# Two modulation columns first, and each head's weight products inside the groups of rope queries

## The edit

The weights' stage as a block of its own is gone. One block, `stage_front`, does both works: the modulation vectors sa and ca are made first, directly in column form, by 32 products with four columns each; then x of batch 0 is normed and turned. Each of the first three batches takes five heads, one in its latent products and one in each of its four groups of queries: the head's transposes stand between the group's two halves, its products behind the second. The heads' results take the PSUM space of the second query buffer, so the queries of these three batches have one PSUM buffer; the last batch, with no heads, alternates two as before. The other four modulation vectors are made behind the queries in four groups of batches 0 and 1. The heads' operands have two buffers for four. The loads for attention's first heads are issued at the start of the last batch, once all heads' stores have landed; SyncE issues every transfer of the block. Loops are written out.

```diff
--- before.py
+++ after.py
@@ stage_weights (removed; it ran as a block of its own, with everything below in it) @@
-                def body(j, mod, more):
-                    for u in range(NI):
-                        h = j * NI + u
-                        if more:
-                            sp.wait_ge(mm, h + 1)
-                            sp.sem_inc(step_s, 1)
-                            load(h + NI, u)
...
-                def body(j, mod, more):
-                    for u in range(NI):
-                        h = j * NI + u
-                        if more or u < NI - 1:
-                            if mod or (j == MJ and not u):
-                                pe.wait_ge(mod_ev, h + 1)
-                            transposes(h + 1, j + (u + 1) // NI, (u + 1) % NI)
-                        pe.wait_ge(ev_q, h + 1)
-                        pe.wait_ge(ev_k, h + 1)
-                        pe.wait_ge(lo_w, h * 2 + 2)
-                        for c in range(DC):
-                            nc.tensor.matmul(pw[:, u % 2, c * P:(c + 1) * P], wqT[:, u % 2, c * P:(c + 1) * P],
-                                             kvT[:, u % 2, 0:P], start=True, stop=True)
-                        nc.tensor.matmul(pm[:, u % 2], kvT[:, u % 2, P:2 * P], wo[:, u], start=True, stop=True).then_inc(mm, 1)
-                        if mod:
-                            v = j * (NI // 2) + u // 2
-                            pe.wait_ge(wm_in[u // 2], j * 16 + 16)
-                            for c in range(DC):
-                                w = wm[:, bass.ds(v, 1), c, (u % 2) * HD:(u % 2 + 1) * HD].rearrange("p a n -> p (a n)")
-                                m = nc.tensor.matmul(pk[0:B, u % 2, KVD:KVD + HD], csT[:, c], w, start=c == 0, stop=c == DC - 1)
-                            m.then_inc(mod_mm, 1)
...
@@ new @@
+class Weights:
+    def __init__(self, K, ctx):
         sb = lambda n, s, d: K.sb(n, s, d, ctx)
+        self.hl = sb("w_hl", [P, 2, 2, D], F32R)
+        self.ml = sb("w_ml", [P, 2, 2, D], F32R)
+        self.hT1 = sb("w_hT1", [P, DC, 2, S], F32R)
+        self.wq = sb("w_wq", [P, 2, DC, P], F32)
+        self.wo = sb("w_wo", [P, 2, D], F32)
+        self.wkv = sb("w_wkv", [P, 2, KVD], F32)
+        self.wqT = sb("w_wqT", [P, D], F32)
+        self.kvT = sb("w_kvT", [P, KVD], F32)
+        self.wm = sb("w_wm", [P, 2, DC, D], F32)
+        self.mrow = sb("w_mrow", [B, 2, D], F32)
+        self.msgn = sb("w_msgn", [B, D], F32)
+        self.csT = sb("w_csT", [P, DC, B], F32)
+def stage_front(K, N, X, A, W, modcol):
...
+    FEW = B - 1
+    assert NG == TB == DC == 4 and ROPE + ROPE == P and 1 + FEW * (NG + 1) == H
+
+    head_l = lambda b: 1 + b * (NG + 1)
+    head_g = lambda b, g: head_l(b) + 1 + g
+    MODS = {(0, 1): 2, (0, 3): 3, (1, 1): 4, (1, 3): 5}
+    CHUNKS = {0: [0], 1: [1], 2: [2, 3], 3: []}
...
+        pw, pm = pq[:, 1, 0], pq[:, 1, 1]
+        pr = pc[0:B, 1]
...
@@ sync @@
+                def head(h):
+                    u = h % 2
+                    if h + 2 < H:
+                        sp.wait_ge(mm, h + 1)
+                        load(h + 2)
+                    sp.wait_ge(s_lo, 2 * h + 2)
+                    sp.dma_start(K.wqk_d[h:h + 1].rearrange("a p s c n -> p (a s) (c n)"),
+                                 W.hl[:, u].bitcast(F32)).then_inc(out_s[u], 16)
+                    sp.dma_start(K.mhl_d[h // 2, :, u], W.ml[:, u].bitcast(F32)).then_inc(out_s[u], 16)
...
+                sp.wait_ge(col_mm, 1)
+                load_mod(2)
+                load_mod(3)
+                head(0)
+                for b in range(FEW):
+                    if b + 2 < B:
+                        sp.wait_ge(x_t, b * DC + DC)
+                        load_x(b + 2)
+                    store_h(b)
+                    if b:
+                        store_q(b - 1, NG - 1)
+                    head(head_l(b))
+                    for g in range(NG):
+                        if g:
+                            store_q(b, g - 1)
+                        if g == 1:
                             store_k(b)
+                        elif g == 2:
                             store_c(b)
+                        head(head_g(b, g))
+                        if (b, g) in MODS:
+                            v = MODS[b, g]
+                            if v + 2 < VECS:
+                                sp.wait_ge(mod_mm, v - 1)
+                                load_mod(v + 2)
+                            store_mod(v)
+                b = FEW
+                for u in range(2):
+                    sp.wait_ge(out_s[u], 32 * (H // 2))
+                    sp.wait_ge(mod_out[u], 16 * (len(MODS) // 2))
+                sp.wait_ge(out_h[0], 32)
+                sp.wait_ge(out_k, 2 * KST)
+                sp.wait_ge(out_c, 32)
+                sp.dma_start(A.hT[:, 0].rearrange("p c s n -> p (c s n)").bitcast(F32),
+                             K.hT_d[0].rearrange("p c s n -> p (c s n)")).then_inc(X.pre_h, 16)
+                sp.dma_start(A.cT[:, 0].rearrange("p s n -> p (s n)").bitcast(F32),
+                             K.cT_d[0].rearrange("p s n -> p (s n)")).then_inc(X.pre_b, 16)
+                sp.dma_start(A.kpe[:, 0].rearrange("p s n -> p (s n)").bitcast(F32),
+                             K.kpe_d[0].rearrange("p s n -> p (s n)")).then_inc(X.pre_b, 16)
+                sp.dma_start(A.cv[:, :, :, :].rearrange("p t s n -> p (t s n)").bitcast(F32),
+                             K.c_d[0].rearrange("p t s n -> p (t s n)")).then_inc(X.pre_c, 16)
+                sp.wait_ge(out_q[0], 32)
+                for i in range(2):
+                    A.load_w(sp, i, i)
+                    A.load_q(sp, i, i)
+                    A.raw(sp, i, 0, i, False)
+                store_q(b - 1, NG - 1)
+                store_h(b)
+                for g in range(NG):
+                    store_q(b, g)
+                store_k(b)
...
@@ scalar @@
+                def take(h):
+                    act.wait_ge(tr, h + 1)
+                    nc.scalar.activation(W.wqT[:, :], pw, ACT.Copy).then_inc(ev, 1)
+                    nc.scalar.activation(W.kvT[:, :], pm[:, 0:KVD], ACT.Copy).then_inc(ev, 1)
+
+                def high(h):
+                    u = h % 2
+                    act.wait_ge(mm, h + 1)
+                    if h >= 2:
+                        act.wait_ge(out_s[u], h // 2 * 32)
+                    nc.scalar.activation(W.hl[:, u, 0], pw, ACT.Copy).then_inc(s_hi, 1)
+                    nc.scalar.activation(W.ml[:, u, 0], pm, ACT.Copy).then_inc(s_hi, 1)
...
+                for b in range(FEW):
+                    latents(b)
+                    take(head_l(b))
+                    high(head_l(b))
+                    rope_key(b)
+                    for g in range(NG):
+                        take(head_g(b, g))
+                        high(head_g(b, g))
+                        for c in CHUNKS[g]:
+                            h_high(b + 1, c)
+                        if g == 1:
                             turned(b)
...
@@ vector @@
+                def low(h):
+                    u = h % 2
+                    dve.wait_ge(s_hi, 2 * h + 1)
+                    nc.vector.tensor_tensor(W.hl[:, u, 1], pw, W.hl[:, u, 0].bitcast(F32), ALU.subtract).then_inc(s_lo, 1)
+                    dve.wait_ge(s_hi, 2 * h + 2)
+                    nc.vector.tensor_tensor(W.ml[:, u, 1], pm, W.ml[:, u, 0].bitcast(F32), ALU.subtract).then_inc(s_lo, 1)
...
+                for b in range(FEW):
+                    if b == 0:
+                        norm(1)
+                    latents(b)
+                    rope_key(b, 0)
+                    low(head_l(b))
+                    for g in range(NG):
+                        if g == 0:
+                            dve.wait_ge(k_rot, b + 1)
+                        rotate(b, g)
+                        if g == 0:
+                            rope_key_low(b)
+                        low(head_g(b, g))
+                        for c in CHUNKS[g]:
+                            h_whole_low(b + 1, c)
+                        if g == 1:
                             turned(b)
+                        if (b, g) in MODS:
+                            mod_row(MODS[b, g])
+                        if g == NG - 1 and b + 2 < B:
+                            norm(b + 2)
+                            columns(b + 2)
+                b = FEW
+                for g in range(NG):
+                    if g == 0:
+                        dve.wait_ge(k_rot, b)
+                    rotate(b, g)
+                    if g:
+                        q_low(b, g - 1)
+                latents(b)
...
@@ tensor @@
+                def transposes(h):
+                    u = h % 2
+                    pe.wait_ge(in_s[u], h // 2 * 48 + 48)
+                    if h:
+                        pe.wait_ge(s_lo, 2 * h)
+                    for c in range(DC):
```

(242 more changed lines are left out.)

415 lines of the change are left out of this document (65 added, 350 removed).

## The program it belongs to

```python
mod = (silu(c) @ wmod).reshape(4, 6, 1, 512)       # sa, ca, ga, sb, cb, gb
ga = sign(ga) * maximum(abs(ga), 0.25)             # gb likewise
h = layernorm(x) * (1 + ca) + sa
q = (h @ wq).reshape(b, s, 16, 128 + 64)           # q_nope, q_pe
ckv = h @ wkv_a                                    # c (128), k_pe (64)
q_pe, k_pe = rope(q_pe), rope(k_pe)
kv = (c @ wkv_b).reshape(b, s, 16, 128 + 128)      # k_nope, v
scores = q . concat(k_nope, k_pe) / sqrt(192)      # causal softmax
x = x + ga * ((softmax(scores) @ v) @ wo)
```

## Baseline

| what | value |
| --- | --- |
| time, median of 3 runs | 1530.41 us (1527.6 to 1533.04) |
| the profiled execution: its time, its span | 1535.64 us, 1534.0 us |
| busy over the span: PE, DVE, ACT, POOL | 90%, 55%, 44%, 25% |
| weight stage: last store issued | 99.27 us |
| projection stage: first PE work, first query product | 105.04 us, 127.8 us |
| attention: first product of a head | 271.13 us |
| GB/s in the page's first seven slices (38.35 us each) | 337, 402, 258, 167, 260, 315, 292 |
| rotation's multiply of 128x1024 (L713), x32 | 1219 ns each |

### One profiled run, no edit

The page is one execution under the profiler, slowest core; times in us unless marked ns, Lnnn a source line. Parts: engine busy times, 40 slices in busy tenths (PEclk is TensorE's granted clock), DMA queues, the critical chain, the costliest instruction groups (busy, mean ns, idle before and its releaser), DMA issues. The chain is left out here.

```text
span 1534.0 us, 23817 instructions
## 1 busy us (share of the span) xinstructions
PE 1375.0 (90%) x7108; PEld 1154.1 (75%) x7108; DVE 842.9 (55%) x1741; ACT 667.5 (44%) x1535; POOL 387.2 (25%) x310
## 2 busy tenths in 40 slices
PE   6848886799999999999999999997987999999972
PEld 3426775688888888888888888886875787877861
DVE  2466774466556665666776566654542443433446
ACT  2322221566656666666666656642212232322230
POOL 0003664110001245021550205407361000000061
PEclk9968998999999999999999999997997999999987
DMA  9975687699899668786799766837284688886283
GB/s 337 402 258 167 260 315 292 234 350 324 300 309 321 216 214 295 243 293 219 249 362 356 250 208 228 302 118 282 104 298 177 206 327 320 309 325 249 71 287 136
DMA packets 173234, 403.13 MB, mean 263 GB/s; under 512 B 23980, under 2 KB 81264, under 8 KB 160868
## 3 DMA queue, kind: packets, MB, share of 16 engines
q1 hardware_dynamic: 154248, 299.61, 56.4%
q0 software_dynamic: 18912, 102.57, 17.7%
HBM read 250.56 MB, written 151.57 MB: 262 GB/s over the span
## 5 line engine op out<-in xcount | busy, mean ns | idle before, releaser
L1147 ACT ACTIVATE a_pr<-a_pr,a_stat 128x128 f32<-128x128 f32 (+3 forms) x256 | 141.9, 555 | 114.5 <-DVE a_stat L1218 114.0
L1315 PE MATMUL a_psY<-a_pT,a_cv 128*128 128x256 f32 (+2 forms) x768 | 135.5, 325 | 1.9 <-DVE a_pT L1237 1.9
L1315 PEld LDWEIGHTS a_psY<-a_pT,a_cv 128*128 128x128 f32 x768 | 124.9, 190 | 15.7 <-issue 2.1
L1218 DVE CUSTOM_DVE_ANT_0 a_pr<-a_psS,a_mask 128x128 f32<-128x128 f32 (+3 forms) x256 | 114.6, 486 | 29.2 <-PE a_psS L1303 28.2
L1153 ACT ACTIVATE a_pr<-a_pr,a_stat 128x128 f32<-128x128 f32 (+3 forms) x256 | 122.2, 549 | 0.0
L102 PE MATMUL a_psX<-a_hT,a_wqk 128*128 128x512 f32 (+1 forms) x256 | 100.8, 394 | 10.5 <-DVE a_mask L1208 10.5
L1248 DVE TENSOR_TENSOR n_acc<-a_psZ,n_acc 128x512 f32<-128x512 f32 x125 | 86.4, 691 | 35.3 <-PE a_psZ L104 33.5
L1163 ACT ACTIVATE a_oT<-a_psY 128x512 fp32r<-128x512 f32 x64 | 38.2, 598 | 153.6 <-PE a_psY L1315 153.6
L1232 DVE TENSOR_TENSOR a_oT<-a_psY,a_oT 128x512 fp32r<-128x512 f32 x64 | 44.2, 691 | 106.7 <-ACT a_oT L1163 106.7
L103 PE MATMUL a_psX<-a_hT,a_wqk 128*128 128x512 f32 (+1 forms) x256 | 100.7, 393 | 0.0
L104 PE MATMUL a_psX<-a_hT,a_wqk 128*128 128x512 f32 (+1 forms) x256 | 100.5, 393 | 0.0
(11 more groups left out here) (306 smaller groups left out, 3464.2 us busy)
## 6 DMA issues: line engine op xcount, KB each, us to landing
w1s_d<-a_ws SPq DMA_DIRECT2D x72, 512.0 KB, 3.6
a_wqk<-wqk_d SPq DMA_DIRECT2D x64, 512.0 KB
a_mh<-mhl_d SPq DMA_DIRECT2D x32, 1024.0 KB, 7.1
s_ring<-w1s_d POOLq DMA_DIRECT2D x13, 2048.0 KB, 9.2
w2s_d<-a_ws SPq DMA_DIRECT2D x72, 256.0 KB, 4.0
qpe_d<-p_qs SPq DMA_DIRECT2D x16, 1024.0 KB, 4.5
a_qpe<-qpe_d SPq DMA_DIRECT2D x64, 256.0 KB, 3.1
a_rw<-in_L_ffn_rw SPq DMA_DIRECT2D x128, 128.0 KB, 4.1
```

The costliest lines, as they stand in the source:

```text
L1147: nc.scalar.activation(pr[i], pr[i], ACT.Exp, bias=nmax[:, i:i + 1], scale=-1.0, accum_out=rsum[:, i:i + 1]).then_inc(ex, 1)
L1218: nc.vector.tensor_tensor_reduce(out=pr[i], in0=score[i][:, 0:w], in1=mask[:, S - w:S], scale=-1.0, scalar=3e38, op0=ALU.add, op1=ALU.min, ...
L1315: m = nc.tensor.matmul(psY[:, q0:S], cv[:, j, cs], pT[:, ps, o:o + w], start=n == 0, stop=n == 11)
```

## On the chip

Faster: a run takes 0.99% less time than it did.

The changed kernel takes 1513.83 us (median of 10 runs, 1506.54 to 1526.92) against 1530.46 us (10 runs, 1525.15 to 1535.95): ratio 0.9901, 95% interval 0.9871 to 0.993. That is 16.6 us gained where 39 were forecast, and the time lies outside the forecast's range.

The account below looks back on a forecast made before the run. PE was taken as the merged stage's floor, transfers nearly filling it: start 36 us, batches 52, 52 and 44, last batch 46, in all 230, plus 2 for queueing. Attention 39 us earlier gives 1491 us, range 1479 to 1510.

Parts of the forecast that it names:

- the two old stages have complementary limits: Ahead of attention: weight stage limited by transfers at 403 GB/s, projection stage at 158 GB/s with PE nearly full.
- only the start of attention counts: Work from attention's first product on is unchanged; that product moves from 271.1 us to near 232, 39 us earlier.
- The start, up to the first query product: Block's opening: about 36 us, with two modulation columns, x and its norm ahead of the first query.
- the sum for the first three batches, 52, 52 and 44 us: Merged batches: 5 x 8.4 us each, about 2 us of x transposes, and 4 us modulation products in two batches.
- the wait for the one query buffer: Queries of the merged batches: costs little, since the rotation's two 1.2 us multiplies run during the head's products.
- the forecast's own prices: PE work in the merged batches: 5.4 us per group of 24 products, some 3 us per head.
- transfers nearly fill the time: Before the last batch: about 66 MB, 165 us at 403 GB/s against PE's 184; 2 us added for queueing.
- The last batch and the hand-over: From the last batch's queries to attention: keeps its present 46 us.
- The rival that was named: SyncE's single order: late stores delay head loads, 4 us at 15 heads, 60 us lost, 1551 us; slower 0.05.

## Looking back

### Why the kernel got faster, and why by less than forecast

The main cause: the 16 heads' weight products no longer have time of their own. In the kernel before they took 82 us ahead of all queries (12.7 to 95 us, the six modulation vectors among them). Of the 16 heads of the changed kernel 14 lie between the first query product and that of the last batch. This stretch takes 158.8 us with them and 105.1 us without, so a head costs 3.8 us there, waits included. The proof is the run with all heads ahead of the queries, in the same single block and with four load buffers as the old kernel had them: it took 1559.7 us against 1516.3 us for the changed kernel on the same chip, and attention began 44.3 us later. There a head cost 5.9 us (88.0 us from the first head's product to the sixteenth's).

That run was even 20.7 us slower than the kernel before, so the single block and the changed place of the modulation, taken together, gain nothing in this form without the interleaving; neither was tried alone. Three reservations. It has two query buffers where the changed kernel has one, but the changed kernel lost only 1.7 us to its one buffer. It keeps two buffers for the heads' results where the old kernel had four. And its heads took 89.4 us at a granted clock of 0.77, those of the old kernel 82.3 us at 0.96. An estimate from these rows: at the old pace attention would have begun 7 us earlier, at 284 us, still 13 us behind the 271.1 us of the kernel before. Part of this is that modulation columns, x and its norm now stand ahead of the heads: the first head's product came at 35.6 us there, 12.7 us in the old kernel.

Point by point:

- That the two old stages have complementary limits, and that only the start of attention counts, was right. Attention's first product moved by 22.7 us in one trace and 24.0 in another, the medians by 16.6 and 22.7 us in two sets of rounds. The experts' stage behind it varies by 8 us between executions of one program, so the gap between trace and median is within what was seen to vary; it was not traced to one cause. Attention itself ran somewhat longer than before: 740.2 to 742.2 us from its first to its last product with the head weights in all seven traces of the single block, against 738.0 us in the one trace of the kernel before. This was not followed up.
- The start, up to the first query product, was forecast at 36 us and took 38.8: right in kind, 3 us short.
- The failed step is the sum for the first three batches, 52, 52 and 44 us. It added PE's products, took the wait for the one query buffer as small, and had no term at all for the PSUM space that holds a head's results. The stretch took 158.8 us instead of 148. The query buffer was indeed cheap. The PSUM space of the heads was not: at each batch's start the next head's transposes wait until VectorE has read the last head's results, and VectorE first finished a norm, the latents' low part and the rope key. PE stood still 5.06, 3.12 and 5.96 us there, and its next products came at half the clock; 2.2 us more went ahead of the last batch, in which PE waits for the low part of the last head just made.
- The experiment that shows this moved the head's low part ahead of the latents on VectorE, and nothing else. The three batches took 146.1 us: PE stood still for 9.6 us instead of 18.0, and was busy for 136.4 us instead of 140.8, at a granted clock of 0.99 instead of 0.95. Attention began 12.8 us earlier than in the first trace of the changed kernel and 11.5 us earlier than in the second. The kernel took 1507.8 us on a chip where the old one took 1540.9: ratio 0.980 (0.975 to 0.985), against 0.990 and 0.983 for the change as made.
- The same sum counts 8.4 us twice: the first batch's latent products and the head within them lie ahead of the first query product, and so are in the 36 us already. By the forecast's own prices the stretch is 139.6 us, not 148. PE's busy time of 140.8 us is close to that, so the products were priced well; what is missing are the 18.0 us in which PE stood still, and the double count hid 8.4 us of the miss.
- That transfers nearly fill the time was a worry that the run with the head's low part moved ahead put down: with PE's waits reduced, the stretch from 35 to 190 us moved 348 GB/s instead of 321.
- The last batch and the hand-over were taken over at 46 us (45.1 in the trace before) and took 50.8. Two terms: 2.9 us until the last rotation, 2.9 us between the block's last store and attention's first product (4.75 us against 1.8; 4.7 and 4.8 us in two runs with other orders). In the old kernel 3.5 MB of attention's loads were issued 24 us ahead of the last batch's first query; now they come 3.9 us behind it, since they must wait for the heads' stores to land, and they share the last batch with 8.5 MB of stores. Issuing two stores ahead of those loads moved a ScalarE wait from one store to a later one and left the stretch at 51.6 us, so the place of these two is not the cause. The other stores stayed behind the loads, and no run moved them. That the volume is the cause is argued from the bytes and was not tried; the 2.9 us at the block's end stay open.
- The rival that was named, SyncE's one queue holding back the next head's load, did not happen: PE waited 0.6 us for a head's load in all.

With VectorE in the right order the three batches took 146.1 us, near the forecast's 148, but that agreement is in part luck: 9.6 us of it were still waits, and 8.4 of the 148 us were counted twice. What was missed is a matter of order: the order of one engine's stream was never laid beside the release of the buffers.

### What to carry to other kernels

When work limited by transfers is put beneath work limited by PE, add PE's products for the floor, each once and only those that lie in the stretch, then go through each PSUM buffer and ask who frees it and what stands ahead of that read in the engine's own stream; at the seams between batches, not inside them, that read may be last. Put the read that frees PE's buffer first. Two load buffers can be enough beneath other work (0.6 us of waits here) and far too few alone (78.9 us): judge buffering in the order that will run.

### What the runs showed of the hardware

TensorE's clock after the pauses: the timeline of the changed kernel, PE alone, from 1.7 us behind the end of the 3.12 us wait at 103.91 us.

```profile
105.65 0.63 PE L103 MATMUL p_pq<-w_hT,p_wpe 128*128 128x512 f32 x1
106.07 0.63 PE L104 MATMUL p_pq<-w_hT,p_wpe 128*128 128x512 f32 x1
106.50 0.63 PE L102 MATMUL p_pq<-w_hT,p_wpe 128*128 128x512 f32 x1
...
108.48 0.39 PE L103 MATMUL p_pq<-w_hT,p_wpe 128*128 128x512 f32 x1
108.71 0.40 PE L104 MATMUL p_pq<-w_hT,p_wpe 128*128 128x512 f32 x1
```

Starts are 0.42 to 0.43 us apart at first and 0.23 us later: the levels of 1.2 and 2.4 GHz. The Trainium skill's page "TensorE: Matmul & The Clock Gate" (section "Wait — 56ns, not 53.3ns?") gives 426.7 and 215.7 ns for 512 columns; the trace agrees on the first and has about 0.01 us more on the second. A wait of 3 us thus cost more than itself: with the three waits shortened, PE's busy time in the three batches fell by 4.3 us. Behind the wait of 2.2 us ahead of the last batch the starts stayed 0.23 us apart.

A store landed later when much had been issued ahead of it. The stores of rope queries (1 MB) took 3.8 us at the least, 5.9 in the median and 17.5 at the most in the changed kernel, the longest behind attention's loads (5.75 MB) and 3 MB of stores. The Trainium skill's page "DMA: Bandwidth & Descriptors" (section "Queues, rings and completion order") says that a transfer's semaphore write lands only after all earlier writes of that DMA engine; a store's completion that waits for loads issued ahead of it fits this, though no run here separates the semaphore's wait from the data's own.

Not expected was the price of heads with two load buffers: 78.9 us of PE's waits for loads in one run, and 7.8 us with four, where 29.4 us of waits for VectorE came to the fore.
